# Layer norm behind a graph layer's edge loop: in two passes over all rows, or part by part with the column sums on VectorE

**Profiler page.** How to read it: one execution, slowest core, us unless ns; L and a number is a source line. 1 busy time by engine, 2 the same in 40 slices (tenths; PEclk the granted TensorE clock), 3 DMA queues, 4 the chain that set the end, 5 groups by cost and what they waited for, 6 DMA issues and landing times.

```text
span 3448.1 us, 64307 instructions
## 1 busy us (share of the span) xinstructions
PE 2808.5 (81%) x12128; PEld 1772.2 (51%) x12128; DVE 2659.3 (77%) x5850; ACT 1743.9 (51%) x4487; POOL 2102.9 (61%) x1786
## 2 busy tenths in 40 slices
PE   3786388888888888888888888888888888279998
PEld 2574144544444444444444454444444445278887
DVE  6846588888889888888888888888888888634445
ACT  1322465555556555555556555555655555034443
POOL 1101578887888787888887888888888886300000
PEclk9968599999999999999999899999999989569999
DMA  5351455555555555555555555555555553300000
GB/s 128 117 146 48 123 140 135 136 137 136 133 137 139 136 137 135 137 137 135 136 136 138 131 139 135 138 132 138 137 137 132 137 136 96 81 25 18 18 18 21
DMA packets 388395, 400.76 MB, mean 116 GB/s; under 512 B 189978, under 2 KB 321637, under 8 KB 387929
## 3 DMA queue, kind: packets, MB, share of 16 engines
q0 software_dynamic: 211200, 226.32, 27.2%
q1 hardware_dynamic: 177169, 174.16, 18.9%
HBM read 348.04 MB, written 50.44 MB: 116 GB/s over the span
## 4 chain that ended last, share of the span: by engine, by line
PE 34%; DVE 22%; issue 17%; POOL 11%; DMA 7%; ACT 5%; DVEq 1%; SPq 1%; ACTq 0%; POOLq 0%
POOL shared L777 11%; PE bank L1028 9%; DMA shared<-node_table,src_g 5%; DVE early L1569 4%; DVE shared L1643 3%; PE encP L978 3%; PE bank L988 3%; DVE early L1563 3%; ACT early L1205 3%; PE hdP L1117 2%; PE bank L1117 2%; PE encP L1106 2%; PE hdP L1106 2%; PE bank L1031 2%; PE encP L920 1%
## 5 line engine op out<-in xcount | busy, mean ns | idle before, releaser
L777 POOL DMA_INDIRECT shared<-node_table,src_g x1650 | 2029.0, 1230 | 533.4 <-issue 474.5
L1028 PE MATMUL bank<-shared 125*128 125x264 f32 x3300 | 912.4, 417 | 92.9 <-DVE shared L1643 89.6
L1563 DVE TENSOR_TENSOR early<-early,hdP 125x528 f32<-125x528 f32 x880 | 585.6, 665 | 269.1 <-ACT early L1205 267.8
L1205 ACT ACTIVATE early<-encP 125x528 f32<-125x528 f32 x880 | 507.6, 577 | 539.1 <-PE encP L978 537.2
L1028 PEld LDWEIGHTS bank<-shared 125*128 125x128 f32 x3300 | 619.2, 201 | 311.8 <-DVE shared L1643 210.6
L1569 DVE TENSOR_REDUCE early<-early 125x16 f32<-125x528 f32 x880 | 581.1, 660 | 0.0
L1212 ACT ACTIVATE shared<-iota_w,xnT 125x128 f32<-125x128 f32 x1650 | 534.8, 389 | 0.0
L1643 DVE TENSOR_TENSOR shared<-shared,bank 125x768 f32<-125x768 f32 x550 | 518.8, 944 | 0.3 <-ACT bank L1241 0.3
L978 PE MATMUL encP<-WencP,xnT 21*125 21x264 bf16 x1650 | 381.1, 307 | 149.8 <-ACT early L1205 97.6
L988 PE MATMUL bank<-identb 128*128 128x512 bf16 x1650 | 460.8, 414 | 0.4 <-ACT early L1225 0.4
L982 PE MATMUL hdP<-xnT,MT_mem 126*125 126x264 bf16 x1650 | 391.7, 315 | 0.0
(11 more groups left out here) (300 smaller groups left out, 3101.3 us busy)
## 6 DMA issues: line engine op xcount, KB each, us to landing
xnT<-loc_table SPq DMA_DIRECT2D x110, 461.4 KB
xnT<-window_table SPq DMA_DIRECT2D x550, 65.0 KB
shared<-node_table,src_g POOLq DMA_INDIRECT x1650
state_table<-early SPq DMA_DIRECT2D x110, 132.0 KB, 4.9
window_table<-early SPq DMA_DIRECT2D x50, 173.2 KB
early<-break_table SPq DMA_DIRECT2D x110, 62.5 KB
state_table<-MT_mem SPq DMA_DIRECT2D x1, 6188.0 KB
node_table<-early SPq DMA_DIRECT2D x50, 119.0 KB
```

The lines of the kernel that those rows point to most:

```text
L777: po.indirect_dma_start(out=Gr[:, par, j, :], out_offset=None, in_=node_table, in_offset=bass.IndirectOffsetOnAxis(ap=src_g[:, par, j:j + ...
L1028: mm = pe.matmul(sums[:, 0:HD], M[:, py, j, :], Gr[:, py, j, 0:HD], start=(j == 0), stop=False)
L1205: ac.activation(er[:, u % 2, 0:count, :], encP[0:T, 0:count, 0:HD], ACT.Relu).then_inc(f_relu, 1)
L1563: ve.tensor_tensor(pr[:, u % 2, 0:count, :], er[:, u % 2, 0:count, :], hdP[0:T, 2 * (u % 2):2 * (u % 2) + count, 0:HD], ALU.mult).then_inc ...
```

**Old kernel.**

- time, median of 3 runs: 3453.57 us (3450.79 to 3460.13)
- the profiled execution: time, span: 3449.88 us, 3448.1 us
- busy share of the span: PE 81%, DVE 77%, POOL 61%, ACT 51%
- granted TensorE clock, whole span: 0.909
- 2950 to 3000 us: DVE, POOL, PE busy: 41.62, 26.67, 0.73 us of 50
- 3000 to 3060 us: PE, DVE, ACT busy: 59.24, 20.39, 19.96 us of 60
- granted TensorE clock, 2950 to 3080 us: 0.50

**Task.**

```python
def reference(x, src, dst, edge_attr_3, ...):        # x: 6250 x 256, 206250 edges
    xn = _layernorm(x, axis=-1)
    x = x + gnn(xn, ..., edges) + linear_attention(xn)
    x = x + ffn(_layernorm(x, axis=-1))
    return x

def ffn(x):                                          # B = 1, S = 6250, D = 256, E = 8
    logits = mean(x, axis=rows) @ Wr + br
    # softmax, capacity scale, softmax, the best 2 experts of 8
    # both experts: gelu(x @ W1 + b1) @ W2 + b2, weighted, summed
    return layer_norm(out + x, gamma, beta)
```

**Change tried.** Each part has its own variance, square root, reciprocal, normalisation, transposes and column sums. VectorE's order of work is now a straight-line stream: while part p is completed, part p-1 is normalised and part p-2 is summed from the transposed copy. The matmuls for the column sums are gone from TensorE; a last small reduction adds the ten part sums. `yparts` lies in the scratch area `early`.

```diff
-            pe.wait_ge(s_yr, 1)
-            pe.matmul(bank[7][:, 0:KC], zrow[:, :], zrow[:, 0:KC], start=True, stop=False)
             with pe.Fori(0, NT // 2) as i:
                 for par in range(2):
                     t = 2 * i + par
                     pe.wait_ge(s_yr, t + 1)
                     pe.wait_ge(s_yTr, t + 1)
                     for k in range(KC):
-                        pe.matmul(bank[7][:, k:k + 1], xn[:, par, k * K:(k + 1) * K], onescol[:, :],
-                                  start=False, stop=False)
-                    for k in range(KC):
                         mm = pe.transpose(bank[par][:, k * T:(k + 1) * T], xn[:, par, k * K:(k + 1) * K], ident[0:T, 0:T])
                     mm.then_inc(s_yT, 1)
-            pe.matmul(bank[7][:, 0:KC], zrow[:, :], zrow[:, 0:KC], start=False, stop=True).then_inc(s_ysum, 1)
...
-            ac.wait_ge(s_var, 2)
-            ac.activation(rstd[:, :], rstd[:, :], ACT.Sqrt).then_inc(s_sd, 1)
-            with ac.Fori(0, NT // 2) as i:
...
+            def part_roots(part):
+                ac.wait_ge(s_var, part + 2)
+                roots_of = rstd[:, PER_LOAD * part:PER_LOAD * (part + 1)]
+                ac.activation(roots_of, roots_of, ACT.Sqrt).then_inc(s_sd, 1)
...
+            for part in range(LOADS + 1):
+                if part < LOADS:
+                    part_roots(part)
+                if part:
+                    for t in range(PER_LOAD * (part - 1), PER_LOAD * part):
+                        turned_out(t)
...
+            def part_variance(part):
+                ve.wait_ge(s_mv, LOADS + part + 1)
+                tiles = slice(PER_LOAD * part, PER_LOAD * (part + 1))
+                ve.tensor_scalar(rstd[:, tiles], mv[:, tiles, 1:2].rearrange("p t a -> p (t a)"), EPS, None,
+                                 ALU.add).then_inc(s_var, 1)
+
+            def normal_part(part):
+                ve.wait_ge(s_sd, part + 2)
+                tiles = slice(PER_LOAD * part, PER_LOAD * (part + 1))
+                ve.reciprocal(rstd[:, tiles], rstd[:, tiles]).then_inc(s_rstd, 1)
+                ve.wait_ge(s_rstd, part + 2)
+                for t in range(PER_LOAD * part, PER_LOAD * (part + 1)):
+                    ve.wait_ge(s_yT, t + 1)
+                    normalise(xn[:, t % 2, :], t).then_inc(s_yr, 1)
+
+            def sum_part(part):
+                ve.wait_ge(s_yTr, PER_LOAD * (part + 1) + 2)
+                ve.sem_inc(s_passed, 1)
+                ve.tensor_reduce(yparts[:, :, part:part + 1],
+                                 xnT[:, :, PER_LOAD * part * T:PER_LOAD * (part + 1) * T], AX.X,
+                                 ALU.add).then_inc(s_ypart, 1)
+
             weight_sums(0, 0, 0)
-            with ve.Fori(0, LOADS // 2 - 1) as i:
-                weight_sums(2 * i + 1, 1, i)
-                add_part(2 * i, 0)
-                weight_sums(2 * i + 2, 0, i + 1)
-                add_part(2 * i + 1, 1)
-            weight_sums(LOADS - 1, 1, LOADS // 2 - 1)
-            add_part(LOADS - 2, 0)
-            add_part(LOADS - 1, 1)
-            rsqrt_all(1)
-            with ve.Fori(0, NT // 2) as i:
-                for par in range(2):
-                    t = 2 * i + par
-                    ve.wait_ge(s_yT, t + 1)
-                    normalise(xn[:, par, :], t).then_inc(s_yr, 1)
-            ve.wait_ge(s_ysum, 1)
-            ve.tensor_copy(ysum[:, :], bank[7][:, 0:KC]).then_inc(s_ysum, 1)
+            for part in range(LOADS + 2):
+                if part + 1 < LOADS:
+                    weight_sums(part + 1, (part + 1) % 2, (part + 1) // 2)
+                if part < LOADS:
+                    add_part(part, part % 2)
+                    part_variance(part)
+                if 1 <= part <= LOADS:
+                    normal_part(part - 1)
+                if part >= 2:
+                    sum_part(part - 2)
+            ve.wait_ge(s_ypart, LOADS)
+            ve.tensor_reduce(ysum[:, :], yparts, AX.X, ALU.add).then_inc(s_ysum, 1)
```

More of the change, by code:

```diff
@@ L283, in gps_block @@
         ysum = sb("ysum", [K, KC])
+        yparts = early[:, 0:KC * LOADS].rearrange("p (k l) -> p k l", k=KC)
         r = {n: sb("r_" + n, [1, X8]) for n in
@@ L424, in gps_block @@
         s_ysum = sem("s_ysum")
+        s_ypart = sem("s_ypart")
         s_r, s_rp, s_ra = sem("s_r"), sem("s_rp"), sem("s_ra")
@@ L1083, in _ @@
                     for k in range(KC):
-                        pe.matmul(bank[7][:, k:k + 1], xn[:, par, k * K:(k + 1) * K], onescol[:, :],
-                                  start=False, stop=False)
-                    for k in range(KC):
                         mm = pe.transpose(bank[par][:, k * T:(k + 1) * T], xn[:, par, k * K:(k + 1) * K], ident[0:T, 0:T])
                     mm.then_inc(s_yT, 1)
-            pe.matmul(bank[7][:, 0:KC], zrow[:, :], zrow[:, 0:KC], start=False, stop=True).then_inc(s_ysum, 1)
-            pe.wait_ge(s_ysum, 2)
+            pe.wait_ge(s_ysum, 1)
             for k in range(KC):
@@ L1293, in _, with turned_out @@
                 ac.wait_ge(f_part[n], 16)
-            ac.wait_ge(s_var, 2)
-            ac.activation(rstd[:, :], rstd[:, :], ACT.Sqrt).then_inc(s_sd, 1)
-            with ac.Fori(0, NT // 2) as i:
-                for par in range(2):
-                    t = 2 * i + par
[L1299 to L1302, removed]
+            def part_roots(part):
+                ac.wait_ge(s_var, part + 2)
+                roots_of = rstd[:, PER_LOAD * part:PER_LOAD * (part + 1)]
+                ac.activation(roots_of, roots_of, ACT.Sqrt).then_inc(s_sd, 1)
+            def turned_out(t):
+                ac.wait_ge(s_yT, t + 3)
+                ac.activation(xnT[:, :, t * T:(t + 1) * T],
+                              bank[t % 2][:, 0:KC * T].rearrange("p (k e) -> p k e", k=KC),
+                              ACT.Copy).then_inc(s_yTr, 1)
+            for part in range(LOADS + 1):
[4 more added lines that the diff above has]
+                        turned_out(t)
             for n, (a, b) in enumerate((("logits", "exp"), ("tmp", "exp2"))):
@@ L1784, in add_part @@
                 part_stats(part, LOADS + part)
-            weight_sums(0, 0, 0)
-            with ve.Fori(0, LOADS // 2 - 1) as i:
-                weight_sums(2 * i + 1, 1, i)
-                add_part(2 * i, 0)
-                weight_sums(2 * i + 2, 0, i + 1)
-                add_part(2 * i + 1, 1)
-            weight_sums(LOADS - 1, 1, LOADS // 2 - 1)
-            add_part(LOADS - 2, 0)
-            add_part(LOADS - 1, 1)
-            rsqrt_all(1)
-            with ve.Fori(0, NT // 2) as i:
-                for par in range(2):
-                    t = 2 * i + par
-                    ve.wait_ge(s_yT, t + 1)
-                    normalise(xn[:, par, :], t).then_inc(s_yr, 1)
```

**Outcome.** Change in run time: -0.52%.

| | before | changed |
|---|---|---|
| median | 3453.57 us (5 runs, 3450.79 to 3460.13) | 3436.59 us (5 runs, 3435.32 to 3437.91) |
| ratio | 1 | 0.9948 [0.9933, 0.9962] |
| profiled execution: time, span | 3449.88, 3448.1 us | 3437.91, 3436.1 us |
| rows' stretch in the trace | 116.5 us | 95.2 us |

A forecast was written before the change was run, and what follows sets the result against it. VectorE was to bound the rows' stretch: part 0 to 2952.5, part 1 8.7, parts 2 to 9 82 less 0.6, then the rest, about 3050 against 3059.2. Nine us off 3452 gave 3443 us, range 3436 to 3453.

The forecast's parts named there:

- VectorE would become the bound: Between edge loop and router: column sums leave TensorE, transposes hide under VectorE, and VectorE bounds one longer phase.
- the five normalisations: In each part on VectorE: 0.41 us each, two buffers deep, waiting for transposes of about 0.66 us; 3.2 rather than 2.05.
- The period of a part: VectorE's time per part, from completion, variance, reciprocal, normalisations and reduction: together 10.2 to 10.3 us.
- part 0: First part of the rows' stretch on VectorE: claimed to end near 2952.5 us.
- behind them: After the last part: one normalised part (3.5 us), two reductions (3.2) and the final one (0.2), ending at about 3050.
- The completion: Passing a part through VectorE from its add to its statistics: 4.9 us as now, nearly all VectorE's own work.
- The reduction: New column sum per part on VectorE over 2x625 columns: 1.5 us, estimated from 0.66 us for 528.
- The variance: Per part on VectorE: 0.2 us for the variance.
- the reciprocal with its wait: Per part on VectorE: 0.35 us for the variance's reciprocal and the wait behind it.
- The strongest way to the other side: Hand-overs cost VectorE more; eight additions slowed to 3.64 us by POOL's product add 18 us, about 3461 us; slower: 0.09.
- own square roots cost nothing: Each part's square root lies on ScalarE, idle there, a part ahead, and costs nothing.
- Everything behind shifts unchanged: After the column sums: router, expert weights and expert loop shift 9 us earlier, otherwise unchanged.

**Why the prediction missed the size.**

The prediction was 3443 us in a range of 3436 to 3453; measured were 3436.59 us and a ratio of 0.9948 [0.9933, 0.9962]. The direction was right; the forecast gain was 9 us, from a time before taken as 3452, and the measured one is 17 to 18 us (20 to 21 when the changed kernel was run again, 3429.79 us beside 3450.63). That VectorE would become the bound held. The step that failed is the sum of VectorE's time per part: it was put at 10.2 to 10.3 us and is 9.12, and within it mainly the five normalisations.

The stretch below runs from the start of the first reciprocal of the weights, behind the edge loop, to the end of the column sums that the router takes.

**Main cause of the measured gain: the column sums left TensorE.** In the second pass of the kernel before, TensorE needed 1.17 us for each of 50 tiles, at a granted clock of 0.50, which is the lower of its two levels (1.2 GHz), and VectorE waited 37.4 us for it. With the sums moved to VectorE, the two passes and the single square root kept (VectorE's second loop is written out there), five tiles and their reduction took 4.18 us instead of 5.83, the stretch shrank from 116.5 to 98.0 us (96.7 in a second trace), and the kernel ran at a ratio of 0.9950 [0.9933, 0.9967], the same as the whole change within the intervals. The part-by-part order with own square roots, alone, shrank the stretch to 104.9 us (ratio 0.9968 [0.9957, 0.9980]). The gains don't add: in the stretch 18.5 and 11.6 us alone make 21.3 together, not 30.1. Most of that is one wait that both shorten: VectorE's waits for TensorE before the normalisations are 37.4 us before, 8.8 with the sums moved alone, 29.5 with the order alone and 7.8 with both, so alone they remove 28.6 and 7.9 us and together 29.6, not 36.5.

With the sums moved, the order adds 1.3 to 1.5 us in the stretches that began alike (96.7 against 95.2 and 95.4), and in the times nothing that five runs resolve (3431.60 against 3429.79 us). Nor is it shown that these come from the order. The changed kernel also writes the completion out instead of looping: up to its variance a part takes 4.74 us there, while in the loops the parts come 4.84 and 5.07 us apart by turns. No run had only these loops written out.

**That VectorE becomes the bound was right.** With the reductions cut to 4 of 625 columns the stretch fell by another 11.6 us, to 83.6, while VectorE's waits for TensorE stayed at 7.8 us. Of 12.9 us of reductions taken away, 11.6 came off the stretch.

**The period of a part was said to be 10.2 to 10.3 us and is 9.12.** This is the failed term. Its own terms, 4.9, 0.2, 0.35, 3.2 and 1.5, add up to 10.15, so 10.2 to 10.3 is already high; with 10.15 eight times, and the prediction's other terms, the column sums would have been ready at 3048.7 us and not 3050, a gain of 10.5 us and not 9. Against the 107.6 us that the prediction's stated times (2952.5, 3042.8, 3050) make from the first weight sums (2942.4) on, the stretch so counted took 95.4 us (2949.91 to 3045.34):

| piece | predicted | measured |
|---|---|---|
| part 0 | 10.1 | 7.7 |
| wait for the next load | 0 | 1.1 |
| part 1 | 8.7 | 7.8 |
| parts 2 to 9 | 81.6 | 72.9 |
| behind them | 7.2 | 6.0 |
| sum | 107.6 | 95.4 (from the unrounded pieces) |

Every term of the period was too long, and together they make 1.03 us for a part, which counts eight times:

- The five normalisations: 3.2, measured 2.72, nearly half of the whole. The two figures that the term names, 0.41 us for a normalisation and 0.66 us for a tile's transposes, do not give 3.2. With two buffers VectorE waits for the transposes of only three of a part's five tiles, and 0.41 + 3 x 0.66 + 0.41 is 2.80. The trace has the fifth normalisation start 2.40 us after the first (3026.62, 3029.02), against 2.39 by these figures, and the next instruction 0.32 us later. Between the third and the fifth start (3027.80, 3029.02) TensorE took 0.61 us a tile.
- The completion: 4.9, measured 4.74. Behind the start of the aggregations the next instruction comes after 0.60 us in the loops and after 0.48 where the stream is written out; the waits of 0.23 to 0.26 us at every second part of the loops are gone too.
- The reduction: 1.5, measured 1.36. It lasts 1.45 us, but the next independent instruction starts 1.36 us after it (3020.22, 3021.58).
- The variance, 0.2, measured 0.08, and the reciprocal with its wait, 0.35, measured 0.22. The variance instruction lasts 0.17 us, and again the next one starts before it ends.

So the chain of the two buffers is 0.40 of the 1.03 us. Where durations were added in place of starts, 0.08 or 0.09 us too much was counted each time (a normalisation lasts 0.41 us, but two take 0.73): for the last normalisation, the reduction and the variance some 0.26 us. The 0.35 us of the reciprocal was an estimate with no row behind it.

The reduction's estimate by proportion from another reduction of VectorE (0.66 us for 528 columns) was nearly right: it lasts 1.45 us. The Trainium skill lists `tensor_reduce` at the plain 1x rate for bf16 and fp32 alike (VectorE: DVE Perf Modes, section "The perf-mode tier table"). For fp32 the trace agrees: from 528 to 1250 elements the duration grows from 0.66 to 1.45 us, 1.1 ns an element.

**Part 0 was carried over from a trace in which it was slowed.** Before, the first addition lasts 3.64 us, as GpSimd's second product starts just ahead of it; in the changed kernel's two traces the addition starts first and lasts 1.49 us, and the two products take 6.07 instead of 4.80 us. Who comes first is not the change's doing: the kernel with only the sums moved showed 3.56 us once and 1.49 us once. The shorter addition is 2.1 us, but not all of it is won, as VectorE then waits 1.1 us for the next load: from the first reciprocal to the weight sums of the third load it is 9.6 us before and 8.5 in the changed kernel. So about 1.1 us of the difference between the two profiled stretches are the luck of the trace before, not a gain. It is in the 21.3 us and in the 11.6 us of the order alone, but not in the 18.5 us of the sums alone, whose trace began with the long addition too. The Trainium skill has the rule behind this (SBUF — State Buffer, section "SBUF: two separate sides"): a VectorE instruction with two SBUF inputs and a GpSimd instruction that reads SBUF share a port pair under an exclusive lock, and whichever starts first keeps it for its whole length. The traces agree: GpSimd's product ends 3.33 us after its start when the addition is 0.28 us ahead of it, and lasts about 2.4 us when it has the port (two in 4.80).

**The strongest way to the other side didn't happen.** It had the written-out, alternating stream cost VectorE more at hand-overs, with GpSimd's product stretching eight additions to 3.6 us. In the changed kernel the ten additions average 1.439 us, and VectorE waits 0.2 us for GpSimd in all: each product is released by the reciprocal just ahead of the addition and starts 0.28 us behind the addition, so the addition comes first. VectorE's waits for TensorE fell to 7.8 us, and the written-out completion is 0.1 to 0.3 us a part shorter than the looped one.

**That the own square roots cost nothing was right.** In the cycle from 3020 to 3029 us ScalarE does one in 0.21 us after 5.04 us of idle time; one table load serves all ten, and VectorE never waits for a root.

**"Everything behind shifts unchanged" holds within scatter.** From the end of the column sums to the end of the span the six other traces took 387.8 to 390.3 us, and the first of the changed kernel 390.8. There TensorE's granted clock rose from 0.50 to 1.00 some 5.6 us after its first expert matmul instead of 3.1 before; in the second trace of the same kernel it rose 3.7 us in. The edge loop scatters more, with the rows' loads starting from 2935.7 to 2944.6 us over seven traces of the same code, so a difference of two profiled spans says little here, and the stretch has to be compared.

**What to carry to other kernels.**

Where one engine waits for another, ask first which work of the slower one the waiting one can take over: 200 one-column matmuls replaced by ten reductions gave nearly all that moving them and interleaving the whole stretch gave together, with a fraction of the edit. Two changes that remove the same wait don't add, so price them together against the next bound. And in a stretch that one engine fills, write its period down as starts: which instruction waits for which buffer, and when the next one begins. Here VectorE waits for the transposes of three tiles of a part, and the term of 3.2 us is as long as nearly five of them. With durations added in place of starts that made 1.03 us too much in one cycle, and eight times over two thirds of the 12.2 us by which the stretch was forecast too long.

**What the runs showed of the hardware.**

One-column matmuls are dear: four records of 125x1 outputs took TensorE 0.85 to 1.0 us a tile at the lower clock, more than the two 125x125 transposes of the same tile (0.66 us). The records overlap: tiles came 1.17 us apart with the sums, and 0.61 us apart without them. Consecutive independent VectorE instructions overlap at their ends by about 0.08 us (0.41 us long, 0.32 apart; 1.45 long, 1.36 apart). TensorE stayed at a granted clock of 0.50 throughout the stretch in all seven traces. In the kernel before it was busy for 59.24 of the 60 us from 3000 to 3060, with one-column matmuls and 125-column transposes, and the clock rose to 1.00 some 3.1 us after the start of the expert matmuls (5.6 and 3.7 us in the two traces of the changed kernel).
